# Attention output and cross attention fed with float16 halves, straight from the DMA transposes

## The edit

The probabilities' float16 halves are no longer turned back into float32: TensorE multiplies the transposed float16 halves, scaled by 16384, as they land, so the copies by ScalarE and GpSimd are gone, and GpSimd's scaling of the row sum too. The values are scaled by a power of two for each of their rows (one feature each, found by VectorE through the exponent bits), split into float16 halves and turned by one DMA transpose in each batch, in place of four TensorE transposes and a split from PSUM; the attention output is scaled back as it is read from PSUM. The normalised x of the cross product is scaled by 2048 and split into float16 halves. ScalarE makes the high half of the probabilities, VectorE keeps the low half and makes the reciprocal and its product with 16384; on VectorE these two now stand ahead of the next tile's row maximum. The transposed tiles are held for two heads, where they were held for one.

```diff
-            v = pair("v", [P, NT, HD])
+            v_rows = sb("v_rows", [P, 2, S], F16)
+            v16 = sb("v16", [P, 2, NT, HD], F16)
+            v_max = sb("v_max", [P, 1])
+            v_min = sb("v_min", [P, 1])
+            v_factor = sb("v_factor", [P, 1])
+            v_back = sb("v_back", [P, 1])
...
-            turned16 = sb("turned16", [P, NT, 2 * NT, P], F16)
-            wkv = turned16[:, 0:2].rearrange("p a c d -> p a (c d)").bitcast(F32)\
-                                  .rearrange("p a (c d) -> p a c d", c=KC)
-            xw = turned16[:, 2].rearrange("p c d -> p (c d)").bitcast(F32).rearrange("p (a c) -> p a c", a=2)
+            turned16 = sb("turned16", [P, 2, NT, 2 * NT, P], F16)
...
-            rsum14 = sb("rsum14", [P, 2, NT])
             rinv = sb("rinv", [P, 2, NT])
-            pT = [pair(f"pT{n}", [P, NT, S]) for n in range(2)]
+            rinv14 = sb("rinv14", [P, 2, NT])
             at = [pair(f"at{n}", [P, S]) for n in range(2)]
-            l2T = pT[(H - 1) % 2]
-            xpT = pT[XH % 2]
+            l2T = sb("l2T_hi", [P, KC, S], F16), sb("l2T_lo", [P, KC, S], F16)
...
-            ITEMS_AFTER = (VALT, XQ, XK, VAL)
-            ITEM_BANK = [ps_q] * 4 + [ps_s[0], ps_s[1], ps_q, ps_q, ps_s[0], ps_s[1], ps_pv]
-            P_SCALE = 16384.0
+            ITEMS_AFTER = (VALT, XQ, XK)
+            ITEM_BANK = [ps_q] * 4 + [ps_s[0], ps_s[1], ps_q, ps_q, ps_s[0], ps_s[1]]
+            P_SCALE, H_SCALE = 16384.0, 2048.0
+            EXPONENT, ONE = 0x7F800000, 1 << 23
+            SMALLEST = 2.0 ** -90
...
-            def turned_tiles(i, par, j):
-                tiles = [(2, j + 1)] if j < NT - 1 else [(1, 0)]
-                if isinstance(i, int) and i == 2 and j == 0:
-                    tiles = [(2, 0)] + tiles
-                return [(i - lag, par if lag == 2 else 1 - par, t) for lag, t in tiles if at_work(i, lag, H + 1)]
+            def turned_probabilities(p, c):
+                return turned16[:, p, :, c, :], turned16[:, p, :, NT + c, :]
...
-                    if n >= NT:
-                        sp.wait_ge(pt_hi_made, START + n - NT + 1)
-                        sp.wait_ge(pt_lo_made, START + n - NT + 1)
-                    sp.dma_start_transpose(turned16[:, j], prob16[:, j % 2].rearrange("p a n -> p (a n)"))\
+                    sp.wait_ge(pv_mm, last_use(b, H, h))
+                    if h < 2:
+                        sp.wait_ge(xm_mm, START + b * NT)
+                    sp.dma_start_transpose(turned16[:, h % 2, j], prob16[:, j % 2].rearrange("p a n -> p (a n)"))\
                       .then_inc(p_turned[j], 16)
...
+                        if i == 1 and j == NT - 1:
+                            sp.wait_ge(v_split, b + 1)
+                            sp.wait_ge(pv_mm, START + b * H)
+                            sp.dma_start_transpose(v16[:].rearrange("p a c d -> p (a c) d"),
+                                                   v_rows[:].rearrange("p a n -> p (a n)")).then_inc(v_turned, 16)
...
-                def scale_sum(b, h, p, j):
-                    pool.wait_ge(exp_made, START + tiles_before(b, h, j + 1))
-                    pool.tensor_tensor(rsum14[:, p, j:j + 1], rsum[:, p, j:j + 1], scale_col[:], ALU.mult)\
-                        .then_inc(rsum_scaled, 1)
-                def turned_lo(b, h, p, j):
-                    pool.wait_ge(p_turned[j], turn_count(b, h))
-                    if j == 0:
-                        pool.wait_ge(pv_mm, last_use(b, H, h))
-                        if isinstance(h, int) and h < 2:
-                            pool.wait_ge(xm_mm, START + b * NT)
-                    pool.tensor_tensor(pT[p][1][:, :, j * P:(j + 1) * P], turned16[:, j, NT:2 * NT, :],
-                                       scale_col[:].unsqueeze(2).to_broadcast((P, NT, P)), ALU.mult)\
-                        .then_inc(pt_lo_made, 1)
...
-                        if j == 0 and at_work(i, 2, H + 1):
-                            scale_sum(b, i - 2, par, NT - 1)
-                        if j > 0 and at_work(i, 1, H + 1):
-                            scale_sum(b, i - 1, 1 - par, j - 1)
...
-                        if not (isinstance(i, int) and i < 2):
-                            for h, p_h, t in turned_tiles(i, par, j):
-                                turned_lo(b, h, p_h, t)
...
                     for c in range(KC):
                         mm = mm3(pe, acc[t][:], (l2T[0][:, c, t * P:(t + 1) * P], l2T[1][:, c, t * P:(t + 1) * P]),
-                                 (xpT[0][:, c, :], xpT[1][:, c, :]), c == 0, c == KC - 1)
+                                 turned_probabilities(XH % 2, c), c == 0, c == KC - 1)
...
-                                pe.wait_ge(pt_hi_made, START + tiles_before(b, h, NT))
-                                pe.wait_ge(pt_lo_made, START + tiles_before(b, h, NT))
-                                if not (isinstance(h, int) and h == 0):
+                                for t in range(NT):
+                                    pe.wait_ge(p_turned[t], turn_count(b, h))
+                                if isinstance(h, int) and h == 0:
+                                    pe.wait_ge(v_turned, b * 16 + 16)
+                                else:
                                     pe.wait_ge(at_lo_made, START + b * H + h)
                             for c in (2 * j, 2 * j + 1):
-                                mm = mm3(pe, ps_pv[:], (v[0][:, c, :], v[1][:, c, :]),
-                                         (pT[p][0][:, c, :], pT[p][1][:, c, :]), c == 0, c == NT - 1)
+                                mm = mm3(pe, ps_pv[:], (v16[:, 0, c, :], v16[:, 1, c, :]),
+                                         turned_probabilities(p, c), c == 0, c == NT - 1)
...
-                def turned_hi(b, h, p, j):
-                    act.wait_ge(p_turned[j], turn_count(b, h))
-                    if j == 0:
-                        act.wait_ge(pv_mm, last_use(b, H, h))
-                        if isinstance(h, int) and h < 2:
-                            act.wait_ge(xm_mm, START + b * NT)
-                    act.activation(pT[p][0][:, :, j * P:(j + 1) * P], turned16[:, j, 0:NT, :], ACT.Copy,
-                                   scale=1.0 / P_SCALE).then_inc(pt_hi_made, 1)
+                def split_hi(b, h, p, j):
+                    act.wait_ge(rinv_scaled, tiles_before(b, h, j + 1))
+                    if j > 1:
+                        act.wait_ge(p_turned[j - 2], turn_count(b, h))
+                    elif not (isinstance(b, int) and b == 0 and isinstance(h, int) and h == 0):
+                        act.wait_ge(p_turned[j + 2], turn_count(b, h - 1))
+                    act.activation(prob16[:, j % 2, 0, :], prob[:, j % 2, :], ACT.Copy,
+                                   scale=rinv14[:, p, j:j + 1]).then_inc(p_hi16_made, 1)
...
-                            act.activation(at[p][0][:], ps_pv[:], ACT.Copy).then_inc(at_hi_made, 1)
+                            act.activation(at[p][0][:], ps_pv[:], ACT.Copy, scale=v_back[:]).then_inc(at_hi_made, 1)
...
-                        for h, p_h, t in turned_tiles(i, par, j):
-                            turned_hi(b, h, p_h, t)
+                        if j == 0 and at_work(i, 2, H + 1):
+                            split_hi(b, i - 2, par, NT - 1)
+                        if j > 0 and at_work(i, 1, H + 1):
+                            split_hi(b, i - 1, 1 - par, j - 1)
...
-                                       ACT.Copy).then_inc(l2_hi, 1)
+                                       ACT.Copy, scale=H_SCALE).then_inc(l2_hi, 1)
...
-                def normalise(b, h, p, j):
-                    dve.wait_ge(rsum_scaled, START + tiles_before(b, h, j + 1))
-                    dve.reciprocal(rinv[:, p, j:j + 1], rsum14[:, p, j:j + 1]).then_inc(rsum_inv, 1)
+                def values_scale(b):
+                    n = b * 4
+                    dve.wait_ge(item_pre, START + b * 2 + 2)
+                    dve.tensor_reduce(v_max[:], vf, AX.X, ALU.max)
+                    dve.tensor_reduce(v_min[:], vf, AX.X, ALU.min, negate=True).then_inc(v_prepared, 1)
+                    dve.wait_ge(v_prepared, n + 1)
+                    dve.tensor_scalar(v_max[:], v_max[:], v_min[:], SMALLEST, ALU.max, ALU.max).then_inc(v_prepared, 1)
+                    dve.wait_ge(v_prepared, n + 2)
+                    dve.tensor_scalar(v_max[:].bitcast(I32), v_max[:].bitcast(I32), EXPONENT, None, ALU.bitwise_and)\
+                       .then_inc(v_prepared, 1)
+                    dve.wait_ge(v_prepared, n + 3)
+                    dve.tensor_scalar(v_factor[:].bitcast(I32), v_max[:].bitcast(I32), -1.0, 268.0 * ONE,
+                                      ALU.mult, ALU.add)
+                    dve.tensor_scalar(v_back[:].bitcast(I32), v_max[:].bitcast(I32), -28.0 * ONE, None, ALU.add)\
+                       .then_inc(v_prepared, 1)
+                def values_split(b):
+                    dve.wait_ge(v_prepared, b * 4 + 4)
```

(107 more changed lines are left out.)

2 lines of the change are left out of this document (removed).

## The program it belongs to

```python
    # self attention, on the normalised x
    q = (x @ Wq + bq).reshape(B, S, H, D)
    k = x @ Wk + bk
    v = x @ Wv + bv
    scores = jnp.einsum('bnhd,bmd->bnhm', q, k) * scale
    attn = jax.nn.softmax(scores, axis=-1)
    out = jnp.einsum('bnhm,bmd->bnhd', attn, v)
    out = out.reshape(B, S, H * D)
    return out @ Wo + bo
...
    # cross attention: teacher_logits is the normalised x, teacher_features the context
    energy = jnp.einsum('bnd,bmd->bnm', query, key)
    attention = jax.nn.softmax(energy, axis=-1)
    x_m = jnp.einsum('bln,bmn->blm', teacher_logits, attention)
...
    x = x + _L0_attn_ref(_layernorm(x, axis=-1), ...)
    x = x + _L0_xattn_ref(_layernorm(x, axis=-1), ctx_1024, ...)
    x = x + _L0_ffn_ref(_layernorm(x, axis=-1), ...)
```

## Where the time went without the edit

| | |
|---|---|
| time, median of 3 runs (lowest, highest) | 2057.23 us (2051.67, 2060.26) |
| the profiled execution: time, span in the trace | 2052.3 us, 2050.5 us |
| TensorE (PE) busy | 1934.1 us, 94% |
| VectorE (DVE) busy | 1410.3 us, 69% |
| ScalarE (ACT) busy | 756.1 us, 37% |
| GpSimd (POOL) busy | 759.0 us, 37% |
| mean granted TensorE clock | 0.983 of full speed |

### Its profile

The page is one execution under the profiler, slowest core; times in us unless marked ns, Lnnn a source line. Parts: engine busy times, 40 slices in busy tenths (PEclk is TensorE's granted clock), DMA queues, the critical chain, the costliest instruction groups (busy, mean ns, idle before and its releaser), DMA issues.

```text
span 2050.5 us, 27875 instructions
## 1 busy us (share of the span) xinstructions
PE 1934.1 (94%) x8336; PEld 1556.2 (76%) x8336; DVE 1410.3 (69%) x2475; ACT 756.1 (37%) x1503; POOL 759.0 (37%) x823
## 2 busy tenths in 40 slices
PE   5999889989999879778999999999999999999999
PEld 4777767767777657566788888888888888888887
DVE  5999989997999869889655444554555554555443
ACT  3666546663666546445221111221112112121211
POOL 4787558874787548666011011111001100110000
PEclk9999999999999999989999999999999999999999
DMA  7666456652766446775012111111112111121102
GB/s 182 142 132 135 78 108 135 137 118 57 143 133 133 98 87 134 116 116 108 29 54 58 35 49 51 54 41 49 48 46 61 38 46 48 51 59 34 49 23 82
DMA packets 432035, 169.02 MB, mean 82 GB/s; under 512 B 353896, under 2 KB 406888, under 8 KB 431976
## 3 DMA queue, kind: packets, MB, share of 16 engines
q1 hardware_dynamic: 431976, 168.37, 37.4%
HBM read 79.44 MB, written 4.98 MB: 41 GB/s over the span
## 4 chain that ended last, share of the span: by engine, by line
PE 51%; DVE 0%; issue 0%; ACT 0%
PE bank L183 17%; PE bank L184 17%; PE bank L185 17%; PE bank L377 0%; DVE x L1467 0%; DVE inter_lo L1460 0%; DVE act_buf L1453 0%; ACT inter_hi L1406 0%
## 5 line engine op out<-in xcount | busy, mean ns | idle before, releaser
L353 POOL TENSOR_TENSOR dq_w<-dq_turned,scale_cols 128x512 f32<-128x512 f16 x90 | 105.8, 1176 | 858.3 <-DMA dq_turned<-dq_codes 815.3
L663 POOL TENSOR_TENSOR pT_lo<-turned,scale_col 128x512 fp32r<-128x512 f16 x272 | 306.0, 1126 | 77.6 <-DMA turned<-prob 73.4
L1110 DVE SCALAR_TENSOR_TENSOR prob<-prob,rinv 128x512 f16<-128x512 f32 x272 | 269.6, 991 | 9.7
L1396 ACT ACTIVATE act_buf<-bank 128x512 f32<-128x512 f32 x128 | 76.5, 598 | 497.5 <-PE bank L185 497.5
L969 ACT ACTIVATE pT_hi<-turned 128x512 fp32r<-128x512 f16 x272 | 171.3, 631 | 213.2 <-DMA turned<-prob 212.3
L959 ACT ACTIVATE prob<-bank,neg_max 128x512 f32<-128x512 f32 x272 | 185.6, 682 | 142.6 <-DVE neg_max L1116 142.3
L1453 DVE TENSOR_TENSOR act_buf<-act_buf,bank 128x512 f32<-128x512 f32 x128 | 87.9, 687 | 216.9 <-PE bank L185 216.9
L1107 DVE TENSOR_SCALAR prob<-prob,rinv 128x512 f16<-128x512 f32 x272 | 197.3, 725 | 44.6 <-DMA turned<-prob 24.6
L653 POOL TENSOR_TENSOR rsum<-rsum,scale_col 128x1 f32<-128x1 f32 x272 | 139.5, 513 | 166.1 <-ACT prob L959 166.1
L183 PE MATMUL bank<-wd_hi,inter_hi 128*128 128x512 f32 x512 | 199.4, 390 | 0.7 <-DVE x L1467 0.7
L1406 ACT ACTIVATE inter_hi<-act_buf 128x512 fp32r<-128x512 f32 x128 | 80.9, 632 | 322.1 <-DVE act_buf L1453 322.1
(11 more groups left out here) (157 smaller groups left out, 4380.5 us busy)
## 6 DMA issues: line engine op xcount, KB each, us to landing
scale_cols<-scales_T SPq DMA_DIRECT2D x96, 256.0 KB
wq_st<-in_L_attn_Wq_dram SPq DMA_DIRECT2D x64, 256.0 KB, 3.2
wo_st<-in_L_attn_Wo_dram SPq DMA_DIRECT2D x64, 256.0 KB, 3.0
turned<-prob SPq DMA_TRANSPOSE x272, 3.1
x<-in_x_dram SPq DMA_DIRECT2D x4, 1024.0 KB, 8.3
packed<-L_ffn_gate_W_packed_dram SPq DMA_DIRECT2D x16, 256.0 KB, 3.0
packed<-n_L_ffn_up_W_packed_dram SPq DMA_DIRECT2D x16, 256.0 KB, 3.1
packed<-L_ffn_down_W_packed_dram SPq DMA_DIRECT2D x16, 256.0 KB, 4.1
```

Source lines behind the costliest of these rows:

```text
L353: pool.tensor_tensor(dq[2][n % 2], dq[1][n % 2], scale_cols[:, n % 3, :], ALU.mult).then_inc(dq_weight, 1)
L663: pool.tensor_tensor(pT[p][1][:, :, j * P:(j + 1) * P], turned16[:, j, NT:2 * NT, :], scale_col[:].unsqueeze(2).to_broadcast((P, NT, P)), ...
L1110: dve.scalar_tensor_tensor(out=prob16[:, j % 2, 1, :], in0=prob[:, j % 2, :], scalar=rinv[:, p, j:j + 1], in1=prob16[:, j % 2, 0, :], op0= ...
```

## Forecast, written ahead of the run

In attention TensorE and VectorE limit together; with VectorE relieved, TensorE alone limits the steady heads. Steady heads 26 us, last batch 36 and batch changes 10 make 72 us: 2057 becomes 1985 us, range 1945 to 2035.

## Measured

Faster: a run takes 4.3% less time than it did.

The changed kernel takes 1967.62 us (median of 4 runs, 1965.87 to 1971.6), against 2056.2 us for the kernel before (now four runs, where the table of the time before has three): a ratio of 0.9572, 95% interval 0.9546 to 0.9599, 88.6 us less. The forecast of 1985 us was right in direction, and the time lies inside its range of 1945 to 2035 us.

What follows compares the result with a forecast made beforehand.

Steps and rivals of the forecast that it cites:

- VectorE gives way and TensorE is the limit: In the steady heads, VectorE loses about 2.3 us of each head and TensorE becomes the only limit, at about 229 ns.
- the first three batches: About 42 steady heads of 48 matmuls go from 242 to about 229 ns, 26 us; shorter batch changes, 10 us.
- the gain from the values: From batch to batch: without value transposes the change is shorter, by an estimated 10 us.
- the last batch: In the last batch's attention, 600 matmuls go from 300 to about 240 ns, giving 36 us.
- float16 streams no faster: In the matmuls on TensorE: a float16 matmul streams no faster, though float16 weights may load faster and add some.
- The rival that did not come: VectorE's reciprocal waits for the exponential, serialising each tile; 0.15 us more over 272 tiles loses 41 us: 2098 us; slower, 0.08.

## Review

### Why the prediction was right, and where its sum was wrong

**The main cause.** In the kernel before VectorE was full: busy 95 of 100 us in the steady heads, 11.0 us of work in a head of 11.5 us, while TensorE's 48 matmuls at 232 ns need 11.1 us. It was full for two reasons at once: it made both float16 halves, and GpSimd's copies lengthened its operations (the high half 0.49 us alone and 0.90 us in the median beside GpSimd). The change took both away, VectorE's work fell to 8.9 us a head, and TensorE became the only limit of the steady heads (the middle heads of a batch) at 11.0 us. This is shown by undoing: of the 88.6 us gain 60.3 remain with the high half back on VectorE, 64.5 with GpSimd's copies put back (read by nothing), and with both back none remains and the kernel is 32.3 us slower than before. Either relief alone, beside the float16 operands, keeps most of the gain. In the steady heads this is because both free the same engine: VectorE's work is 9.0 us a head with the copies back, 10.6 with the high half back, and both leave the head at 11.0 us; with both back it is 11.9 us and the head takes 12.3. Elsewhere the two act in different places: by the traces the high half on VectorE costs 20.0 of its 23.0 us in the first three batches, the copies 11.2 of their 18.5 us in the last batch, and there VectorE's low half is hardly longer for them (900 ns against 875).

**Right: VectorE gives way and TensorE is the limit.** The forecast said that VectorE would lose 2.3 us of work per head and TensorE would pace the steady heads at 229 ns a matmul. Measured: 2.0 us (11.0 less 8.9) and 228 ns, with TensorE busy 100 of 100 us. The 229 was met with some luck: it stood for all 48 matmuls at one pace, while the float32 ones of these heads follow every 232 ns, and the mean came down to 228 because the float16 ones, forecast to be no faster, take 216. The low half also shortened, from 1022 to 896 ns, which was not in the forecast; with GpSimd's copies put back alone it is still 908, so their absence by itself does not explain it.

**Mis-sized: the first three batches.** The forecast had 26 us in 42 steady heads and 10 us in the shorter step from batch to batch, 36 in all; measured 48.7. The steady heads gave less (27 periods, 0.5 us each: 13.5 us), since by the start times of the exponentials a head took 11.5 us, 240 ns a matmul and not the 242 ns of records counted in a stretch, and since only nine periods of a batch are steady, not fourteen. The starts and ends of the batches gave the rest: the last three head periods of batch 2 fell from 38.8 to 32.7 us, and with the high half back on VectorE they take 36.7 us, so two thirds of that are lost again when VectorE is full.

**Failed: the gain from the values.** The forecast expected the step between batches to shorten by 10 us in all because four TensorE transposes and a split are gone. From a batch's last exponential to the next batch's first the three steps together went from 81.6 to 78.8 us, and the head period that follows grew in two of them (in batch 2 from 16.1 to 17.7 us): counted to the second head nothing was gained (129.9 us, before and after). Counted to the third head 9.5 us were (173.3 to 163.8), but in that second head TensorE had waited 2.0 us for GpSimd's copy of the probabilities in batches 2 and 3, with the granted clock at 0.75 and 0.76 over that head, and it waits for no such copy now. No run puts the values' transposes back, so the 10 us are not shown for them.

**Mis-sized: the last batch.** The forecast had 36 us, from a pace of 240 ns in a stretch of 600 matmuls; measured for these 600 were 262 ns and 23 us (180 to 157), and 27.6 us for the whole batch. VectorE's pass no longer holds the six heads beside which the feed-forward weights are unpacked (they take 14.4 us in the mean with the high half back on VectorE, 14.6 without, 17.2 before), but the transposes do in part: with the loads of scale columns beside them cut to a sixteenth these heads go from 14.6 to 12.8 us in the mean and the kernel to 1957.7 us. A limit that the forecast had not looked at was waiting behind the first.

**Failed: float16 streams no faster.** The forecast took float16 matmuls at the pace of float32 ones. In the steady heads they follow each other every 216 ns, float32 halves every 232 ns. With float32 operands in the values' matmuls alone the gain was 79.1 us and steady heads 11.13 us: the float16 operands themselves are worth 6 us (by the times of the two kernels) to 10 us (by their gains).

**Not in the forecast: TensorE's clock.** The sum reckoned with one clock, while the granted clock around the last batch's same 600 matmuls was 0.93 before and is 1.00 now. By the mean clocks of the two runs, 0.983 and 0.994, TensorE was at the lower of the clock's two levels (1.2 of 2.4 GHz) for some 70 us before and for some 24 now. At that level float32 matmuls follow every 0.43 us (284 to 288 us in the kernel before), against 0.23, so this is worth up to about 23 of the 83.0 us between the two profiled runs; all three figures are estimates, and no run isolates the clock from TensorE's waits, after which it had fallen. It shows best behind the last exponential, where 6.3 us were gained and the forecast had none: the granted clock of the first 53 us there was 0.94 and is 1.00, and with GpSimd's copies back it is 0.97 and 3.8 of the 6.3 us are lost again.

That the total came so near is in part the sum of opposite misses: too much was forecast for the steady heads (26 us against 13.5) and the last batch (36 against 27.6), too little for the starts and ends of the first three batches (10 against 35), and nothing for the end of the run (6.3).

**The rival that did not come.** The way to a slower kernel was that the reciprocal, now ahead of the next row maximum, would tie maximum, exponential and halves into one chain. In the steady heads TensorE shows no wait for an exponential and is busy throughout: the cycle fits within the 2.75 us (11.0 over 4) that a tile now has.

**Open.** With the high half on VectorE and GpSimd's copies both back the kernel is 32.3 us slower than the one before. VectorE's new small product (154 ns, four times a head) and the longer low half of the attention output (752 ns for 677) make 0.7 us a head, close to the 0.8 us between 11.5 and 12.3; no run isolates this. In the kernel before, TensorE also waited some 0.3 us in each steady head for GpSimd's copy of the head's last tile; the copies put back are read by nothing and do not bring this wait back, so its share of the gain is not known. GpSimd's step on the row sums, and transposed tiles held for one head only, were not put back either.

### What to carry to other kernels

Two causes that fill the same engine hide each other: undo them one by one and together, since either alone seemed to be worth a quarter to a third of the gain and both together were worth more than all of it. Before moving a pass, look at whether the operations of the full engine have two durations, and what runs on its neighbours when they are long; and after a relief, look in each stage for the limit that stands next, since the steady heads stopped at TensorE and the last batch in part at its DMA traffic. When TensorE's waits go, look at its granted clock too: it can rise with them and add to the gain.

### What the runs showed of the hardware

An operation of VectorE from float32 to float16 over 128x512 takes 0.48 us alone and up to 1.38 us beside a GpSimd operation; one with two tensor inputs 0.75 and up to 1.67 us. That GpSimd's copies cost 1.3 us of VectorE's time in each head (11.9 with them, 10.6 without, VectorE making both halves; 9.0 and 8.9 when ScalarE makes the high half) was not expected: by its own busy share of 78% GpSimd had seemed to have time to spare.

The weight loads of the changed kernel's float16 matmuls (minimum, median and maximum in ns):

```profile
L185 PEld LDWEIGHTS bank<-turned,v x256: 97/98/151, 53.4 to 890.4; 128*128 128x128 f16 x128
```

98 ns, where a float32 load takes 188 ns in the same trace. The Trainium skill, "TensorE: Matmul & The Clock Gate", section "Weight-path perf modes — Fast Weight Load (FWL) and DoubleRow", says that loads of 128 weights that are not float32 are read faster, about twofold as measured there; the trace agrees with 188 over 98, a factor of 1.9. The pace of the matmuls changed far less, from 232 to 216 ns in the steady heads; in the trace a load runs beside the matmul ahead of it. In feed-forward float32 matmuls follow every 227 ns.
